# Key and query compression: norm applied before the products on transposed tiles, or behind products on raw transposed x

**Profile.** One profiled execution on the slowest core, in us unless ns is written; L12 is line 12 of the kernel. 1 busy time (PEld: TensorE's weight loads), 2 busy tenths in 40 slices (PEclk: granted clock), 3 DMA queues, 4 the chain that ended last, 5 costly groups with the idle time before them and its releaser, 6 DMA issues.

```text
span 2577.0 us, 38721 instructions; the slowest of 8 cores (2560.9 to 2577.0 us)
## 1 busy us (share of the span) xinstructions
PE 2390.9 (93%) x13793; PEld 1112.9 (43%) x14064; DVE 1245.8 (48%) x1689; ACT 1083.7 (42%) x1217; POOL 244.2 (9%) x428
## 2 busy tenths in 40 slices
PE   3889998999999999999999997999999998999994
PEld 1555444444444444444444443444445444444442
DVE  2774002777767676777776675110223333333224
ACT  2764113666666666666666665000223211121002
POOL 0111000111011111111011100000000000001000
PEclk8999999999999999999999999999999999999997
DMA  9566631666776666666766458844666765667664
GB/s 224 171 196 115 102 66 19 70 80 80 89 88 77 80 85 81 78 78 83 93 82 78 58 66 164 195 142 154 206 186 188 211 180 165 202 205 244 216 203 163
DMA packets 49355, 339.23 MB, mean 132 GB/s; under 512 B 13840, under 2 KB 13840, under 8 KB 26640
## 3 DMA queue, kind: packets, MB, share of 16 engines
q0 software_dynamic: 32464, 159.50, 41.1%
q1 hardware_dynamic: 16704, 177.22, 21.5%
HBM read 429.07 MB, written 92.27 MB: 202 GB/s over the span
## 4 chain that ended last, share of the span: by engine, by line
PE 80%; DMA 6%; DVE 6%; issue 5%; ACT 3%; DVEq 0%; ACTq 0%; POOL 0%; SPq 0%; POOLq 0%
PE MB L1092 31%; PE Qb L681 8%; PE PC L707 7%; PE SL L619 7%; PE UP L277 7%; PE SL L628 5%; PE KVb L660 4%; PE KP L252 4%; PE KVb L667 4%; DMA xh<-xb 2%; DMA xp<-xb 2%; ACT PT L775 2%; DMA wp<-wo_s 1%; DVE acc L872 1%; DVE ropes L820 1%
## 5 line engine op out<-in xcount | busy, mean ns | idle before, releaser
L775 ACT ACTIVATE PT<-SL,negB 128x1024 bf16<-128x1024 f32 x512 | 569.8, 1113 | 358.4 <-PE SL L628 181.6
L872 DVE TENSOR_TENSOR acc<-acc,PT 128x1024 f32<-128x1024 f32 x416 | 511.6, 1230 | 273.8 <-ACT PT L775 269.0
L1092 PE MATMUL MB<-wp,ln2T 128*128 128x512 bf16 x2002 | 454.4, 381 | 4.4 <-DVE ofh L1348 1.8
L1092 PE MATMUL MB<-wp,out_all 128*128 128x512 bf16 x2004 | 444.5, 381 | 9.2 <-DMA wp<-wo_s 7.0
L681 PE MATMUL Qb<-q_cT,wqb 128*128 128x512 bf16 x1120 | 317.7, 379 | 9.9 <-DVE ropes L820 7.3
L707 PE MATMUL PC<-PT,v 128*128 128x512 bf16 x1011 | 301.7, 379 | 13.2 <-DVE oc L879 8.7
L619 PE MATMUL SL<-q_nT,k_nT 128*128 128x512 bf16 x962 | 291.1, 379 | 17.1 <-DVE negB L856 13.7
L1092 PEld LDWEIGHTS MB<-wp,out_all 128*128 128x128 bf16 x2048 | 200.0, 98 | 246.1 <-issue 11.1
L1092 PEld LDWEIGHTS MB<-wp,ln2T 128*128 128x128 bf16 x2048 | 200.0, 98 | 241.2 <-issue 7.7
L1351 DVE BATCH_NORM_STATS2 stt<-ofh 128x6 f32<-128x512 bf16 x128 | 88.8, 694 | 344.6 <-ACT ofh L1221 338.0
L277 PE MATMUL UP<-ln1T_own,wqa 128*128 128x512 bf16 x768 | 169.7, 379 | 0.6
(11 more groups left out here) (146 smaller groups left out, 2038.1 us busy)
## 6 DMA issues: line engine op xcount, KB each, us to landing
wp<-wo_s SPq DMA_DIRECT2D x32, 2048.0 KB, 10.3
wp<-wb_s SPq DMA_DIRECT2D x32, 2048.0 KB, 11.2
xh<-xb SPq DMA_DIRECT2D x32, 1024.0 KB, 7.5
wo_s<-wo POOLq DMA_DIRECT2D x16, 2048.0 KB, 23.4
wb_s<-wbt POOLq DMA_DIRECT2D x16, 2048.0 KB, 23.0
wqb<-wqb POOLq DMA_DIRECT2D x16, 1152.0 KB, 16.8
xp<-xb POOLq DMA_DIRECT2D x64, 256.0 KB, 10.7
wqa<-wqa POOLq DMA_DIRECT2D x12, 1024.0 KB, 10.1
```

What stands on the lines that cost most here:

```text
L775: s.activation(out=PT[e % NPT], in_=SL[slot_of(r)][:], func=AF.Exp, bias=negB[h % 2], scale=CSCALE).then_inc(s_exp, 1)
L872: v.tensor_tensor(out=acc_b if r == KT - 1 else acc_f, in0=acc_f, in1=PT[e % NPT], op=ALU.add).then_inc(s_add, 1)
L1092: inst = t.matmul(MB[tt][:], act, WP[pc % 3][:, k2, :], start=(k == 0), stop=(k == 31 and st < 2))
```

**Old kernel.**

| | us |
|---|---|
| Time, median of 3 (lowest, highest) | 2575.15 (2571.75, 2576.51) |
| Span of the profiled execution, slowest core | 2577.0 |
| Cores, lowest to highest span | 2560.9 to 2577.0 |
| TensorE busy (matmul) | 2390.9 (93%) |
| VectorE busy | 1245.8 (48%) |
| ScalarE busy | 1083.7 (42%) |
| GpSimd busy | 244.2 (9%) |

**Task.**

```python
def layernorm(x):  # over the last axis
    return (x - mean(x)) / sqrt(var(x) + 1e-5)

def rmsnorm(x, w):
    norm = sqrt(sum(x * x)) * n ** -0.5
    return x / (norm + 1e-6) * w

h = layernorm(x)                          # x: (4, 2048, 4096) f32
q_c = rmsnorm(h @ w_qa, g_qa)             # 4096 -> 1536
kv = h @ w_kva                            # 4096 -> 512 + 64
k_c, k_rope = rmsnorm(kv[..., :512], g_kva), rope(kv[..., 512:])
# then q_c @ w_qb, k_c @ w_kvb, attention with 32 heads, @ w_o,
# x = x + layernorm(attention); x = x + layernorm(ffn(layernorm(x)))
# (ffn: 4096 -> 4096 base product and a routed rank-16 addition)
```

**Modification.** x comes in transposed by the host's layout, in four groups of 512 tokens, and is cast to bf16 by the load, in 8 pieces per group; so are the key weights. TensorE multiplies raw x. A block of 64 columns of ones beside the key weights gives the sum of each token over its features. ScalarE squares the pieces, VectorE adds them up to 4 x 512, and a product with ones gives the sum over partitions. With the column sums of the weights (taken by VectorE as two bf16 parts and summed by TensorE), the mean is subtracted behind the product. The standard deviation is not applied to the norms' inputs: it scales the small constant in the divisor of the keys' and the queries' own norm. Keys come out with features on partitions, so they are not transposed.

```diff
-    xb_d = din("xb", [S, D])
+    xb_d = din("xb", [Q, D])
+    xt_d = din("xt", [NG, 128, DK, GW])          # NG = 4, DK = 32, GW = 512
-    def t_wave1(t, i, w): ...
-    def t_kv(t, i, part): ...
-    def t_kc_transposes(t, i): ...
+    def t_key_mm(t, n, j, k):
+        if k == 0 and 5 * n + j >= 6:
+            t.wait_ge(s_kout, 5 * n + j - 5)
+        return t.matmul(key_bank(n, j)[:], wkva_b[:, k, key_cols(j)],
+                        x_chunk(n, k), start=(k == 0), stop=(k == DK - 1))
+    def t_group(t, n):
+        for p in range(NPC):                      # NPC = 8 pieces, PK = 4
+            t.wait_ge(s_xin[p], 16 * (n + 1))
+            if n == 0:
+                t.wait_ge(s_wkva[p], 16)
+            if p < NPC - 1:
+                for k in range(PK * p, PK * p + PK):
+                    for j in range(5):
+                        t_key_mm(t, n, j, k)
+            else:
+                for j in range(5):
+                    for k in range(PK * p, PK * p + PK):
+                        inst = t_key_mm(t, n, j, k)
+                    inst.then_inc(s_kmm, 1)
+            if n >= 1 and p == 0:
+                t_x_squares(t, n - 1)             # 4 products with ones into SX
+            if n >= 1 and p == 2:
+                t_key_squares(t, n - 1)           # 4 products with ones into SK
+        if n == 0:
+            t_wkva_sums(t)                        # 10 products of one column
     def t_q_unit(t, n):
+        if n == 0:
+            t.wait_ge(s_kout, 5 * NG)
         if n >= 2:
-            t.wait_ge(s_qev, n - 1)
+            t.wait_ge(s_qraw, n - 1)
...
+        if c == 0:
+            t.wait_ge(s_qws, f + 1)               # 2 products of one column: CSQ
     def s_compress(s):
+        for n in range(NG):
+            for p in range(NPC):
+                s_x_squares(s, n, p)              # 128 x 2048
+                if n >= 1 and p == 0:
+                    s_key_squares(s, n - 1)       # 4 of 128 x 512
+                if n >= 1 and p == 2:
+                    s_x_std(s, n - 1)             # Ln, Exp, Exp
+                if n >= 1 and p == 3:
+                    s_key_norm(s, n - 1)          # Ln, Exp
+                if n >= 1 and p == 4:
+                    s_key_scale(s, n - 1)         # Ln, Exp
+    def v_wkva_sums(v, p):
+        v.wait_ge(s_wkva[p], 16)
+        piece = wkva_b[:, PK * p:PK * p + PK, :].rearrange("p k f -> p f k")
+        then_read(v, v.tensor_reduce(out=wtmp, in_=piece, axis=AX.X, op=ALU.add))
+        then_read(v, v.tensor_tensor(out=wacc, in0=wacc, in1=wtmp, op=ALU.add))
+    def v_x_squares(v, n, p):
+        then_read(v, v.tensor_tensor(out=q[:, 0:1024], in0=q[:, 0:1024],
+                                     in1=q[:, 1024:2048], op=ALU.add))
+        if p % 2 == 0:
+            v.tensor_tensor(out=xpart[:, p // 2, :], in0=q[:, 0:512], in1=q[:, 512:1024],
+                            op=ALU.add).then_inc(s_xtr, 1)
...
+    def v_key_out(v, n, j):
+        v.wait_ge(s_kmm, 5 * n + j + 1)
+        v.scalar_tensor_tensor(out=k_cT[:, j - 1, cols(n)], in0=mean_b[n % 2],
+                               scalar=ncs_k[:, j:j + 1], in1=key_bank(n, j)[:],
+                               op0=ALU.mult, op1=ALU.add).then_inc(s_kout, 1)
     def v_compress(v):
+        for n in range(NG):
+            for p in range(NPC):
+                if n == 0:
+                    v_wkva_sums(v, p)
+                if p < NPC - 1:
+                    v_x_squares(v, n, p)
+                if n >= 1 and p == 1:
+                    v_x_var(v, n - 1)
+                if n >= 1 and p == 3:
+                    v_key_guard(v, n - 1)
+                if n >= 1 and p == 4:
+                    v_krope(v, n - 1)
+                    v_key_scale(v, n - 1)
+            if n == 0:
+                v_wkva_sums_out(v)
+            v_mean(v, n)
+            v_key_out(v, n, 0)
+            v_x_squares(v, n, NPC - 1)
+            for j in range(1, 5):
+                v_key_out(v, n, j)
+    def g_compress(g):
+        for p in range(NPC):
+            g_x_piece(g, 0, p)
+            g.dma_start(out=wkva_b[:, PK * p:PK * p + PK, 0:KVR + RD],
+                        in_=wkva_d[:, PK * p:PK * p + PK, :]).then_inc(s_wkva[p], 16)
+        for n in range(1, NG):
+            for p in range(NPC):
+                g_x_piece(g, n, p)
+        g_load_wqa(g, 0)
+        g_load_wqa(g, 1)
```

More of the change, by code:

```diff
@@ L21 @@
 KT, QT, HLF = S // 128, Q // 128, RD // 2
+KW = KVR + RD + 64
+NG, GW = S // 512, 512
+GORD = (2, 3, 0, 1)
+PK = 4
+NPC = DK // PK
 CSCALE = float((ND + RD) ** -0.5)
@@ L120, in build_program @@
     tiny_col = cc.put("tiny", 128, [1], F32)
[L121 to L130, removed]
+    ncs_k = cc.put("ncs_k", 128, [KW // 128], F32)
+    ncs_q = cc.put("ncs_q", 128, [QRK], F32)
     gqa_b = cc.put("gqa_b", 128, [QRK], F32)
@@ L155, in then_read @@
         v.wait_ge(s_chain, chain_n[0])
-    s_const, s_constg, s_vc = sem("constants"), sem("constants_cast"), sem("vconst")
+    s_constg, s_vc = sem("constants_cast"), sem("vconst")
+    s_const = sem("scales_in")
     s_tab = sem("query_tables")
[L160 to L174, removed]
+    s_wkva = [sem(f"wkva_in{i}") for i in range(NPC)]
+    s_xin = [sem(f"x_in{i}") for i in range(NPC)]
+    s_tabk = sem("key_tables")
+    s_wsum = sem("wkva_piece_summed")
@@ new lines, in build_program @@
+    s_wcs = sem("wkva_column_sums")
+    s_kmm = sem("key_unit_done")
+    s_kout = sem("key_unit_out")
+    s_xsq = sem("x_squares")
+    s_xtr = sem("x_squares_added")
+    s_sx = sem("x_squares_summed")
+    s_var = sem("x_variance")
+    s_xln = sem("x_var_log")
+    s_std = sem("x_std")
+    s_rst = sem("x_rstd")
+    s_ksq = sem("key_squares")
+    s_sk = sem("key_squares_summed")
+    s_kn = sem("key_norm")
+    s_kd = sem("key_divisor")
+    s_kl = sem("key_log")
+    s_krs = sem("key_scale")
@@ L183, in build_program @@
+    x_own = x_own.rearrange("p (c k) t -> p c k t", c=2)
     va = Place(A0, OA0)
[L184 to L201, removed]
+    wkva_b = va.put("wkva_b", 128, [DK, KW], BF16)
@@ new lines, in build_program @@
+    wqa_b = [va.put(f"wqa{i}", 128, [DK, 128], BF16) for i in range(2)]
+    wqa_b.append(Place(V0, V0 + 8192).put("wqa2", 128, [DK, 128], BF16))
+    x_lo = Place(Q0, A0).put("x_lo", 128, [24, GW], BF16)
+    x_hi = Place(va.off - 8192, va.off).put("x_hi", 128, [8, GW], BF16)
+    vx = Place(V0 + 30720, OA0)
+    xpart = vx.put("xpart", 128, [4, GW], BF16)
+    xsq = [vx.put(f"xsq{i}", 128, [PK * GW], BF16) for i in range(2)]
+    wcol = [vx.put("wcol_hi", 128, [KW], BF16)]
+    wacc = Place(vx.off, OA0).put("wacc", 128, [KW], F32)
@@ new lines, in build_program @@
+    kr_t = vx.put("kr_t", 128, [GW], F32)
+    vx = Place(V0 + 47104, OA0)
+    tabk = vx.put("tabk", 128, [2, GW], F32)
+    kr_x = vx.put("kr_x", 128, [GW], F32)
+    std_x = [vx.put(f"std_x{i}", 128, [GW], F32) for i in range(2)]
+    mean_b = [vx.put(f"mean_b{i}", 128, [GW], F32) for i in range(2)]
+    vx = Place(V0 + 62976, OA0)
+    ksq = vx.put("ksq", 128, [KVK, GW], BF16)
+    vx = Place(V0 + 62976, OA0)
+    wtmp = vx.put("wtmp", 128, [KW], F32)
+    wcol.append(vx.put("wcol_lo", 128, [KW], BF16))
@@ L203, in build_program @@
+    vx = Place(V0 + 34816 + 4096, OA0)
+    qacc = vx.put("qacc", 128, [128], F32)
+    qcol = [[vx.put(f"qcol{i}{j}", 128, [128], BF16) for j in range(2)] for i in range(2)]
+    sq_c = [Place(V0 + 34816 + 1024 * i, OA0).put(f"sq_c{i}", 128, [512], BF16)
+            for i in range(2)]
     xv = xb_d.rearrange("(t p) d -> t p d", p=128)
     psA = ExitStack()
-    TB = [psA.enter_context(nc.psum_tensor(f"TB{i}", [128, 1024], BF16))
-          for i in range(3)]
-    KC = psA.enter_context(nc.psum_tensor("KC", [128, 1024], BF16))
@@ L209, in build_program @@
[L209 to L212, removed]
+    KA = [psA.enter_context(nc.psum_tensor(f"KA{i}", [128, GW], F32)) for i in range(6)]
+    SX = psA.enter_context(nc.psum_tensor("SX", [128, GW], F32))
+    SK = psA.enter_context(nc.psum_tensor("SK", [128, GW], F32))
     psA.close()
     psA2 = ExitStack()
+    CSQ = psA2.enter_context(nc.psum_tensor("CSQ", [128, 512], F32))
@@ L226, in t_wave1 @@
[L226 to L268, removed]
+    def x_chunk(n, k):
+        if n == 1:
+            return x_lo[:, k, :] if k < 24 else x_hi[:, k - 24, :]
+        return x_own[:, 0 if n == 2 else 1, k, :]
@@ new lines, in t_wkva_sums, with t_x_squares @@
+    def t_wkva_sums(t):
+        t.wait_ge(s_wsum, 1)
+        for j in range(5):
+            for i in range(2):
+                inst = t.matmul(SK[:, j:j + 1], wcol[i][:, key_cols(j)],
+                                ones128[:, 0:1], start=(i == 0), stop=(i == 1))
+        inst.then_inc(s_wcs, 1)
+    def t_x_squares(t, n):
+        t.wait_ge(s_xtr, NPC * (n + 1))
+        if n >= 1:
+            t.wait_ge(s_kr, n)
+        for i in range(4):
+            inst = t.matmul(SX[:], ones128, xpart[:, i, :], start=(i == 0), stop=(i == 3))
+        inst.then_inc(s_sx, 1)
```

(197 more changed lines are left out.)

229 lines of the change are left out of this document (77 added, 152 removed).

**Outcome.** Run time went down by 1.4%.

| | before | after |
|---|---|---|
| Time, median (us) | 2575.15 (3 runs, 2571.75 to 2576.51) | 2540.52 (4 runs, 2539.0 to 2545.11) |
| Ratio, 95% interval | | 0.9862 (0.9841 to 0.9882) |
| Span of the profiled execution, mean of the 8 cores | 2568.5 | 2534.4 |
| First product of the q projection, mean of the 8 cores | 234.1 | 197.4 |

The kernel is 35 us faster, where 44 were forecast.

The account below looks back on a forecast made before the run. The prediction took TensorE to bound the old key tiles, the q projection and all behind it. The q projection would start near 185 us, 50 earlier, with 5 given back: net about 44, so 2531 us, range 2516 to 2551.

Parts of the forecast that it names:

- the old tiles were set by TensorE, with its transposes and half-empty products: Key stage before the change: one 128-token tile per 11.41 us, set by TensorE with its transposes and 64-column products.
- the first group ends near 60 us and TensorE is then held for about 7: New key stage, first group: loads take 53 us, end near 60; weights' column sums, mean and first copies then hold TensorE.
- The load: First group's data: 4.2 MB of x and 4.7 MB of weights by casting loads at 168 GB/s, 53 us.
- The hold of 7 us: Behind the first group: the weights' column sums, the mean and the first copies out hold TensorE about 7 us.
- the later groups are bound by TensorE, 117 us: New key stage, last three groups: 3 x 34.6 us of products, 7 for sums, 6 for hand-overs; loads of 25 us under them.
- The feared pacing by norms handed between engines: Key groups: fixed order between VectorE and ScalarE paces them at 62 us each, time 2592 us; chance of slower 0.04.
- 5 us are given back behind it: In the q projection: column-sum products, a wait on the last key copies and one more norm step cost 5 us.
- nothing later can absorb the rest: Behind the q projection: TensorE is nearly always busy, so the remaining gain, net about 44 us, stays.

**Why the prediction missed part of the gain, and where it held.**

The time came out at 2540.5 us where 2531 was forecast, inside the range of 2516 to 2551; the gain is 35 us, ratio 0.9862 (0.9841 to 0.9882), and 44 were forecast.

**The main cause of the gain.** Two things, of about equal size, brought the start of the q projection, the stage behind the keys, forward from 234.1 to 197.4 us. First, a quarter of the key products now runs under the first load. Twelve of sixteen tiles at 11.41 us are 137 us, so the old kernel stood a quarter of the way at 97 us; the new one stands there at 78. With TensorE made to wait in the new kernel for the whole first load, the q projection started 26.8 us later and the kernel took 2570.3 us, so without this overlap the new start would be slower than the old one. Second, the other three quarters take 119 us instead of 137, for the most part because TensorE no longer stands in a loop with two other engines. In the old kernel each tile of 128 rows went VectorE (statistics), ScalarE (two normalisations of 2.09 us), TensorE (transposes), ScalarE and VectorE (copies), and each waited for the one before. With three quarters of the normalisation left out of the old kernel, and TensorE's work untouched, a tile took 10.42 us instead of 11.41 and the q projection started 17.6 us earlier. With seven of eight transposes left out instead it started only 5.4 us earlier, as the loop stayed at 11.2 us on average, where it had been 11.5. (TensorE's granted clock averaged 0.97 in that run instead of 1.00; what part that had was not separated.) With both cuts it started 28.0 us earlier.

**That the old tiles were set by TensorE, with its transposes and half-empty products: this step fell.** It rested on a chain of waits in which most pieces were TensorE's, since TensorE was nearly always busy and the loop stood only 1 us a tile above its own work. What the loop cost is read in TensorE's waits, 11.9 us for normalised tiles in 130 us. TensorE's own work fell little: 10.42 us per 128 tokens when it was fed, against 39.8 / 4 = 9.95 us in the new kernel's last three groups, hand-overs included. So of the 18 us that these three quarters won, 12 x (11.41 - 10.42) = 12 are the loop and 12 x (10.42 - 9.95) = 6, by subtraction, are TensorE's work. That it fell so little has a plain reason, here as an estimate over all of the keys: gone are 512 transposes (0.91 us for 16, so 29 us) and 512 products of 64 columns (0.03 us each, 15 us), but 128 products of 512 columns (28 us) and 32 with ones (7 us) came in their place, 9 us less in all. The sum of the forecast survived because it did not subtract from the old stage; it built the new one from product counts.

**That the first group ends near 60 us and TensorE is then held for about 7: here lie 11 of the 12 us between the forecast start of the q projection, 185 us, and the measured 197.** The second group was to run from 67 us and ran from 78. The group's products ended at 69.5 us on the slowest core and the second ran freely from 78.0. Three terms were mis-sized:

- The load. The last piece landed at 63.4 us. I had 8.9 MB at 168 GB/s; measured were 160 to 163 GB/s from 15 us on and 120 in the first 15 us, and some 9.6 MB had moved by then (120 x 15, 160 x 25 and 163 x 23.4). Tables moved with them, and pieces of the second group, which are issued as those of the first land.
- The products behind the last piece. They took 6.05 us instead of 4.3. TensorE had waited 2.2 us for the piece, and the first of the products ran at the lower granted clock of 1.2 GHz: 0.51 from 63.4 to 66.7 us, 1.00 behind it. The same came back behind the hold, with 0.50 from 78 to 83 us.
- VectorE's column sums of the key weights, one reduction of 4.56 us for each of eight pieces and one addition of 0.83 for all but the first. The hold of 7 us named them, but in VectorE's time I counted the additions of squares and the small operations, and gave the reductions no length. In the first group they leave VectorE hardly a pause, and their last one ends after the products. With them left out, TensorE's wait of 4.06 us for them was gone, the second group started 5.5 us earlier on a core compared in both, the q projection 5 us earlier, and the one run took 2532.7 us. So they are 4 to 5 us of the missing 9. About 6 us of hold stay when they are gone, in which VectorE forms the mean and copies the first keys out, both ordered behind the one-column products; no run changed that order.

The Trainium skill, "VectorE: DVE Perf Modes", section "The perf-mode tier table (the rule you actually need)", says that tensor_reduce has only the 1x mode; with the 0.96 GHz of its section "Specifications" and one element per cycle an estimate is 2560 / 0.96 = 2.7 us. The trace has 4.56, and 7.15 for 4096 elements, 1.75 to 1.78 ns an element, so the measurement decides. The Trainium skill, "SBUF — State Buffer", section "Door 1: The DMA port swizzle (why `[64,N]` ≈ `[32,N]`)", says that accesses which move on to another 16-byte line at every element pay for it; these reductions read elements that lie 1280 bytes apart in the key weights and 256 in the q weights, the trace agrees in direction, and no run here read them side by side.

**That the later groups are bound by TensorE, 117 us: held.** They took 119 us. With 6 us of VectorE's additions removed from each, the start of the q projection moved by 0.6 us. The feared pacing by norms handed between engines did not appear: TensorE was busy for 106 of 110 us there, VectorE for 67 and ScalarE for 60.

**That 5 us are given back behind it: held.** The q projection's lead fell from 36.7 us to 33.6 at its end and to 31.0 at the first scores, so 5.7 us were given back. Of the 3.1 us within the q projection an estimate of 1.7 are eight products with ones for the last group's norms (8 x 0.216 us); the rest stays open. The reductions of q weights, 7.15 us each, were hidden there under 14 us of products per block. The end of the q projection is a longer chain:

```profile
373.26 0.76 DVE q_cT L557
374.69 0.71 ACT q_cT L397
...
376.80 0.70 DVE Rq L564
...
378.84 0.58 ACT k_nT L898
...
381.42 3.96 PE Qb L816 x12
```

```profile
409.80 0.57 ACT k_nT L763
...
411.53 2.59 PE Qb L681 x12
```

The first block is from the new kernel's chain, the second from the old one's. VectorE's two steps, 0.76 and 0.70 us, are new. The first keys of the attention are copied out at 378.84 us, 5.7 us after the last q product ended at 373.2; in the old kernel it was 4.1 us (405.7 to 409.80). TensorE waits meanwhile, and its next 12 products take 3.96 us where they took 2.59. I read that as the lower granted clock (0.80 from 370 to 382 us; before, 1.00 from 400 to 440), but no run took this part of the tail away by itself.

**That nothing later can absorb the rest: held.** The lead was 31.0 us at the first scores and 31.9 at the first output product. At the end it was 34.1: the last 2 us arose in the final stage, whose length differs by more than that from core to core in both kernels. So about 32 us are the change's own, 12 short of the forecast, and the rest of the 35 is luck.

**What to carry to other kernels.**

A chain of waits that shows mostly one engine does not prove that this engine sets the pace: where its waits for others add up to 1 us a tile, ask whether a loop through the others stands just above its own work, and shorten each in turn, with an eye on the granted clock, which fell when TensorE's own work was cut. When a stage is rebuilt, price the new one from its own counts. Give every new operation a length, also on an engine with room on average: work that must be complete before the first hand-over counts in full. When a large load stands at the start, cut it into pieces that the products take as they land; here that was worth 27 us.

**What the runs showed of the hardware.**

- A VectorE reduction over an innermost dimension whose elements lie far apart (1280 and 256 bytes) took 4.56 us for 2560 bf16 elements a partition and 7.15 us for 4096, 1.78 and 1.75 ns an element; bn_stats over contiguous f32 took 0.68 us for 512, overhead included.
- A 64-column product behind a 512-column one on the same tile of x cost TensorE 0.03 us, about its share of columns. In the kernel before, the chain of waits shows the starts of such pairs (the 64-column ones lie between):

```profile
98.07 0.22 PE KP L252
...
99.29 0.21 PE KP L252
```

  These are five pairs apart, 0.244 us each, where 512-column products alone start 0.216 us apart (32 in 6.92 us).
- Casting loads that fill the DMA engines (DMA share 1.04 to 1.09) moved 160 to 169 GB/s from 15 to 80 us, and 120 GB/s in the first 15 (0.82).
- After a wait of 2.62 us for a piece of the load, TensorE's next 19 recorded products took 5.65 us, with a granted clock of 0.50 in their first part (43 to 46 us). After a wait of 1.34 us the next 20 took 4.48 us.
